# Two-layer transformer block: later weights loaded behind the q/k stacks, each head's products on one half of the array's rows, zero products in ten steps

### What does this kernel compute?

```python
# x: (16, 256, 128); H = 16 heads of 8; core c takes sequences 2c and 2c+1
x = x + attn0(layernorm(x))      # softmax attention, heads of 8, logits scaled by 1/sqrt(8)
x = x + ffn0(layernorm(x))       # xn @ weight + pooled(xn) @ disha
x = x + attn1(layernorm(x))      # linear attention: elu+1 of q and k, state k^T v, normaliser
x = x + ffn1(layernorm(x))       # ternary fc + gated low rank, relu squared, ternary proj

def attn0(x):
    q, k, v = heads(Wq, bq), heads(Wk, bk), heads(Wv, bv)      # (N, 16, S, 8)
    att = softmax(einsum('nhsd,nhtd->nhst', q, k) * SCALE)
    y = einsum('nhst,nhtd->nhsd', att, v)
    return y.reshape(N, S, D) @ Wp.T + bp

def bitlinear(x, w_latent):
    scale = clip(mean(abs(w_latent), axis=1, keepdims=True), 1e-5, None)
    tern = clip(round(w_latent / scale), -1, 1)
    return x @ (tern * scale).T
```

### What does the change do?

- k_stack has one copy. Each head's logits and scores use the 48 (50 with the maximum rows) rows of its own half of the array; the memsets of the stacks are gone, and the maximum rows go in two DMAs per group, two rows each.
- The loads of w3, w4, w2 and xT (512, 41, 904 and 256 KB) are issued in step 11, behind the stack reads of sequence 1, which move from step 7 to step 11. The stack reads of sequence 0 are issued ahead of the last four part writes of sequence 1, not behind.
- Centring of the weights and the low-rank product move from steps 6, 9 and 11 to 33 and 34, and GpSimd's weight work to steps 22 and 26.
- The 12 zero products in step 9 become one ahead of the logits in each of steps 10 to 19, and nine more in the start.

```diff
-MAX_ROWS = slice(ROWS, ROWS + 4)
+MAX_ROWS = 2
-STAY_WARM = 12
+WARM_STEPS = 20
-BESIDE = [("split", 1), ("stack", 0), ("stack", 1), ("pooled", 0), ("consts", 0), ("centre", 0), ("centre", 1), ("lowrank", 0),
-          ("v", 1), ("scales", 0), ("stay_warm", 0)]
-BESIDE_AT = (0, 0, 7, 0, 2, 6, 9, 11, 12, 18, 9)
+BESIDE = [("stack", 0), ("split", 1), ("stack", 1), ("load_fc", 0), ("load_rest", 0), ("consts", 0), ("v", 1), ("scales", 0), ("fc_signs", 0),
+          ("pooled", 0), ("x_bp", 0), ("tern", 0), ("proj_signs", 0), ("tern", 1), ("centre", 0), ("lowrank", 0)]
+BESIDE_AT = (0, 0, 11, 11, 11, 2, 9, 22, 22, 26, 26, 26, 26, 26, 33, 34)
...
-             [("warm_up", 0), ("stats", 0), ("apply", 0), ("stats", 1), ("qk", 0), ("apply", 1), ("direct", 0), ("split", 0),
+             [("warm_up", 0), ("stats", 0), ("apply", 0), ("fill", 2), ("stats", 1), ("qk", 0), ("fill", 5), ("apply", 1), ("fill", 2), ("direct", 0), ("split", 0),
...
-        k_stack = [sb(f"k_stack{n}", [P, 2, PAIRS, S], BF16) for n in per_seq]
+        k_stack = [sb(f"k_stack{n}", [P, PAIRS, S], BF16) for n in per_seq]
-        centre_bank = score_bank[0:2]
+        centre_bank = max_bank[2]
-        def set_q(engine, n):
-            return engine.memset(q_stack[n][:, :, :].bitcast(F32), 0.0)
-        def set_k(engine, n, half):
-            return engine.memset(k_stack[n][:, half].bitcast(F32), 0.0)
+        def product_rows(half):
+            return slice(half * HALF, half * HALF + ROWS)
+        def max_rows(half):
+            return slice(half * HALF + ROWS, half * HALF + ROWS + MAX_ROWS)
+        def all_rows(half):
+            return slice(half * HALF, half * HALF + ROWS + MAX_ROWS)
...
@@ SyncE
+            def ones_for_max(n):
+                for half in range(2):
+                    sp.dma_start(k_stack[n][max_rows(half)], face_max).then_inc(stack_in[n], 16)
             sp.dma_start(x_sb[0][:, :, :], x[0]).then_inc(x_in[0], 16)
             sp.dma_start(x_sb[1][:, :, :], x[1]).then_inc(x_in[1], 16)
-            sp.dma_start(w3_sb[:, :], w3).then_inc(w3_in, 16)
-            sp.dma_start(w4_sb[:, :], w4).then_inc(w4_in, 16)
-            sp.dma_start(w2_sb[:, :], w2).then_inc(w2_in, 16)
-            sp.dma_start(xT_sb[:, :, :], xT).then_inc(xT_in, 16)
+            for n in per_seq:
+                ones_for_max(n)
+            def load_fc(_):
+                sp.dma_start(w3_sb[:, :], w3).then_inc(w3_in, 16)
+                sp.dma_start(w4_sb[:, :], w4).then_inc(w4_in, 16)
+            def load_rest(_):
+                sp.dma_start(w2_sb[:, :], w2).then_inc(w2_in, 16)
+                sp.dma_start(xT_sb[:, :, :], xT).then_inc(xT_in, 16)
...
-                    sp.dma_start(k_stack[n][rows, half], src[1, half]).then_inc(stack_in[n], 16)
+                    sp.dma_start(k_stack[n][rows], src[1, half]).then_inc(stack_in[n], 16)
...
-                sp.dma_start(q_stack[n][MAX_ROWS, first:first + GROUP // 2, :], neg_maxT[:, g, :]).then_inc(max_rows_in[g], 16)
+                for half in range(2):
+                    sp.dma_start(q_stack[n][max_rows(half), first:first + GROUP // 2, :],
+                                 neg_maxT[MAX_ROWS * half:MAX_ROWS * (half + 1), g, :]).then_inc(max_rows_in[g], 16)
@@ GpSimd
-            set_stacks(0, [0])
+            for n in per_seq:
+                pool.memset(v_hat[n][:, :, :, :, :], 0.0).then_inc(v_pads, 1)
...
@@ VectorE
-            set_k(nc.vector, 0, 1).then_inc(set_by_dve, 1)
...
@@ TensorE
+            def centre(_):
+                pe.wait_ge(pooled_done, 1)
+                pe.wait_ge(max_done, N * H)
+                for half in range(2):
+                    ins = nc.tensor.matmul(centre_bank[:, half_of(half)], w2c("centre"), w2c("ffn", 4 * P)[:, half_of(half)], start=True, stop=True)
+                ins.then_inc(centre_mm, 1)
...
-                return nc.tensor.matmul(out_cols, q_stack[n][:, j, tile_of(t)], k_stack[n][:, half, j, :], start=True, stop=True)
+                return nc.tensor.matmul(out_cols, q_stack[n][product_rows(half), j, tile_of(t)], k_stack[n][product_rows(half), j, :], start=True, stop=True)
...
-                        pe.wait_ge(centred_done, 2)
-                        pe.wait_ge(fbv_done, 1)
...
-                return nc.tensor.matmul(score_bank[e % RING][:, tile_of(t, S)], k_stack[n][:, half, j, tile_of(t)], q_stack[n][:, j, :],
+                return nc.tensor.matmul(score_bank[e % RING][:, tile_of(t, S)], k_stack[n][all_rows(half), j, tile_of(t)], q_stack[n][all_rows(half), j, :],
...
             def core(m, e):
+                if m is not None and DIRECT <= m < WARM_STEPS:
+                    pe.wait_ge(max_done, m - RING + 1)
+                    nc.tensor.matmul(max_bank[m % RING][:, :], blank[:, 0:P], blank[:, :], start=True, stop=True)
...
-            def stay_warm(_):
-                pe.wait_ge(max_done, DIRECT - 1)
-                idle_products(STAY_WARM)
```

More of the change, by code:

```diff
@@ L252, in two_layer_kernel @@
         table_in = sem("table_in")
-        set_by_pool = [sem(f"set_by_pool{n}") for n in per_seq]
-        set_by_dve = sem("set_by_dve")
         max_rows_in = [sem(f"max_rows_in{g}") for g in range(n_groups)]
@@ L292, in two_layer_kernel @@
         PART_WRITES = 2 * 3
-        STACK_READS = 5
+        STACK_READS = 6
         def w1c(name, width=P):
@@ L320, in run_plan @@
                         stages[name](n)
-        def set_q(engine, n):
-            return engine.memset(q_stack[n][:, :, :].bitcast(F32), 0.0)
-        def set_k(engine, n, half):
-            return engine.memset(k_stack[n][:, half].bitcast(F32), 0.0)
-        POOL_SETS = [2, 3]
-        DVE_SETS = 1
+        def product_rows(half):
[4 more added lines that the diff above has]
+            return slice(half * HALF, half * HALF + ROWS + MAX_ROWS)
         block = ctx.enter_context(nc.Block())
@@ L352, in split @@
                 if n == 0:
-                    ones_for_max(0)
                     for part in range(3):
@@ L359, in split @@
                         write_parts(1, part)
[L361 to L366, removed]
             def stack(n):
-                if n == 0:
-                    ones_for_max(1)
                 sp.wait_ge(parts_out[n], 16 * PART_WRITES)
@@ L374, in stack @@
                 for half in range(2):
-                    rows = slice(half * HALF, half * HALF + ROWS)
-                    sp.dma_start(k_stack[n][rows, half], src[1, half]).then_inc(stack_in[n], 16)
+                    rows = product_rows(half)
+                    sp.dma_start(k_stack[n][rows], src[1, half]).then_inc(stack_in[n], 16)
                     sp.dma_start(q_stack[n][rows], src[0, half]).then_inc(stack_in[n], 16)
@@ L387, in store @@
                 sp.dma_start(out[n], x4[n][:, :, :]).then_inc(out_done, 16)
-            run_plan(stages={"split": split, "stack": stack, "send_max": send_max, "out": store})
+            run_plan(stages={"split": split, "stack": stack, "load_fc": load_fc, "load_rest": load_rest, "send_max": send_max, "out": store})
             sp.wait_ge(out_done, 16 * N)
@@ L418, in inv_std, with pooled @@
                 return stage
-            def pooled():
+            def pooled(_):
                 pool.wait_ge(w2_in, 16)
@@ L425, in pooled, with scales @@
                 pool.tensor_scalar(w2c("bk1", 2 * P), w2c("bk1", 2 * P), 1.0, None, ALU.add).then_inc(bias_one_done, 1)
-            def scales():
+            def scales(_):
                 pool.wait_ge(abs_done, 2)
@@ L434, in scales, with over, under, fc_signs @@
                 pool.tensor_scalar(neg_half[:, :], row_scale[:, :], -0.5, None, ALU.mult).then_inc(half_done, 1)
-            def ternary():
-                pool.wait_ge(half_done, 2)
[L439 to L448, removed]
+            def over(m, c, cols):
+                src = w3_sb[:, m * HID:(m + 1) * HID][:, cols]
+                pool.tensor_scalar(tern_pos[:, m, cols], src, half_scale[:, c:c + 1], row_scale[:, c:c + 1], ALU.is_gt, ALU.mult).then_inc(tern_signs, 1)
+            def under(m, c, cols):
+                src = w3_sb[:, m * HID:(m + 1) * HID][:, cols]
+                pool.tensor_scalar(tern_neg[:, m, cols], src, neg_half[:, c:c + 1], row_scale[:, c:c + 1], ALU.is_lt, ALU.mult).then_inc(tern_signs, 1)
+            def fc_signs(_):
+                pool.wait_ge(half_done, 2)
+                for c in range(HC):
+                    over(0, c, tile_of(c))
+                    under(0, c, tile_of(c))
+            def proj_signs(_):
+                over(1, HC, slice(0, HID))
+                under(1, HC, slice(0, HID))
+            def ternary(m):
+                pool.wait_ge(tern_signs, 2 * (HC + m))
+                pool.tensor_tensor(tern[:, m, :], tern_pos[:, m, :], tern_neg[:, m, :], ALU.subtract).then_inc(tern_done, 1)
+            def x_plus_bp(_):
                 for n in per_seq:
@@ L468, in apply @@
```

(29 more changed lines are left out.)

### What did one profiled run look like?

How to read it: one execution, slowest core, us unless ns; L and a number is a source line. 1 busy time by engine, 2 the same in 40 slices (tenths; PEclk the granted TensorE clock), 3 DMA queues, 4 the chain that set the end, 5 groups by cost and what they waited for, 6 DMA issues and landing times.

```text
span 87.6 us, 1990 instructions; the slowest of 8 cores (85.1 to 87.6 us)
## 1 busy us (share of the span) xinstructions
PE 75.2 (86%) x520; PEld 48.5 (55%) x520; DVE 58.3 (66%) x181; ACT 41.8 (48%) x96; POOL 31.1 (35%) x54
## 2 busy tenths in 40 slices
PE   2997679899991699999999699999999699697980
PEld 1333368677740387454455346544679477495770
DVE  3255989976610479999978733463853998985770
ACT  0601079982210228777876585985425444502510
POOL 5434992692000000039999990315000324000000
PEclk9999999999999858999999999999999999999999
DMA  0899929995999960000000000000000000001001
GB/s 5 165 291 257 311 96 250 188 204 119 165 150 150 141 70 0 2 0 13 2 0 2 2 7 2 0 4 0 0 7 0 0 0 0 4 4 60 0 0 60
DMA packets 7882, 5.98 MB, mean 68 GB/s; under 512 B 520, under 2 KB 7336, under 8 KB 7864
## 3 DMA queue, kind: packets, MB, share of 16 engines
q1 hardware_dynamic: 7584, 5.52, 33.2%
q10 hardware_dynamic: 288, 0.34, 1.3%
HBM read 3.99 MB, written 1.84 MB: 67 GB/s over the span
## 4 chain that ended last, share of the span: by engine, by line
PE 62%; DMA 9%; DVE 9%; SPq 8%; issue 6%; ACT 2%; DVEq 1%; ACTq 0%
PE pv_bank L962 10%; PE score_bank L923 9%; DMA q_stack<-qk_parts 9%; PE max_bank L909 8%; PE max_bank L970 7%; SPq L349 4%; PE max_bank L828 3%; PE turn_max_bank L947 3%; PE max_bank L1072 2%; PE max_bank L1017 2%; SPq L376 1%; PE score_bank L838 1%; PE score_bank L1064 1%; PE score_bank L1072 1%; DVE k_masked L650 1%
## 5 line engine op out<-in xcount | busy, mean ns | idle before, releaser
L688 DVE TENSOR_REDUCE neg_max<-max_bank 128x2 f32<-128x512 f32 x32 | 21.5, 689 | 9.1 <-PE max_bank L909 6.6
L571 ACT ACTIVATE probs<-score_bank 128x512 f32<-128x512 f32 x32 | 18.0, 590 | 8.0 <-PE score_bank L923 7.9
L923 PE MATMUL score_bank<-q_stack,k_stack 128*128 128x256 bf16 x64 | 14.1, 281 | 0.0
L909 PE MATMUL max_bank<-k_stack,q_stack 128*128 128x256 bf16 x44 | 11.0, 294 | 2.6 <-DMA q_stack<-qk_parts 2.6
L970 PE MATMUL max_bank<-blank 128*128 128x512 bf16 x30 | 9.0, 467 | 1.6 <-DVE blank L610 1.6
L962 PE MATMUL pv_bank<-probs,v_hat 128*32 128x256 f32 x128 | 10.0, 390 | 0.2 <-ACT probs L571 0.2
L908 PE MATMUL max_bank<-k_masked,q_direct 128*128 128x256 f32 x40 | 9.5, 384 | 0.3 <-DVE neg_max L688 0.3
L909 PEld LDWEIGHTS max_bank<-k_stack,q_stack 128*128 128x128 bf16 x44 | 4.4, 104 | 7.3 <-issue 6.3
L908 PEld LDWEIGHTS max_bank<-k_masked,q_direct 128*128 128x128 f32 x40 | 7.4, 190 | 1.7 <-issue 0.7
L506 ACT ACTIVATE neg_maxT<-turn_max_bank 4x512 bf16<-4x512 bf16 x8 | 4.6, 575 | 6.5 <-PE turn_max_bank L947 6.5
L923 PEld LDWEIGHTS score_bank<-q_stack,k_stack 128*128 128x128 bf16 x64 | 6.0, 101 | 2.1 <-issue 1.2
(11 more groups left out here) (220 smaller groups left out, 142.6 us busy)
## 6 DMA issues: line engine op xcount, KB each, us to landing
w_sb<-w SPq DMA_DIRECT2D x1, 904.0 KB, 9.3
qk_parts<-parts SPq DMA_DIRECT2D x4, 192.0 KB, 3.7
k_stack<-qk_parts SPq DMA_DIRECT2D x4, 192.0 KB
q_stack<-qk_parts SPq DMA_DIRECT2D x4, 192.0 KB
w_sb<-w SPq DMA_DIRECT2D x1, 512.0 KB, 6.8
qk_parts<-parts SPq DMA_DIRECT2D x4, 128.0 KB, 3.8
w_sb<-w ACTq DMA_DIRECT2D x1, 266.0 KB, 5.3
x_sb<-x SPq DMA_DIRECT2D x2, 128.0 KB, 3.9
```

The costliest lines, as they stand in the source:

```text
L571: nc.scalar.activation(probs[:, e % PROBS_RING, :], score_bank[e % RING][:, :], ACT.Exp, scale=SCALE).then_inc(exp_done, 1)
L688: nc.vector.tensor_reduce(neg_max[:, m // GROUP, :, m % GROUP], max_bank[m % RING][:, :].rearrange("p (t s) -> p t s", t=TT), AX.X, ALU.ma ...
L909: return nc.tensor.matmul(out_cols, q_stack[n][:, j, tile_of(t)], k_stack[n][:, half, j, :], start=True, stop=True)
L923: return nc.tensor.matmul(score_bank[e % RING][:, tile_of(t, S)], k_stack[n][:, half, j, tile_of(t)], q_stack[n][:, j, :], start=True, sto ...
```

### What were the times without the change?

| | |
|---|---|
| time, median of 3 runs | 90.7 us (90.48 to 92.2) |
| profiled execution, its own time | 90.22 us |
| span of the slowest core in it (core 7) | 87.6 us |
| granted TensorE clock, mean by core | 0.980 to 1.000 |
| PE busy | 75.2 us (86%) |
| DVE busy | 58.3 us (66%) |
| ACT busy | 41.8 us (48%) |
| POOL busy | 31.1 us (35%) |
| logits by stack, 44 matmuls | 294 ns each |
| maxima, 32 reductions | 689 ns each |
| exponentials, 32 | 590 ns each |
| DMA from the SyncE queue | 7584 packets, 5.52 MB |

### Did it help?

Change in run time: +13.3%.

The kernel after takes 102.23 us (median of 9 runs, 100.88 to 103.08), the kernel before 90.59 us (10 runs, 89.36 to 93.78). The ratio is 1.1326, with a 95% interval of 1.1229 to 1.1424: 11.6 us slower. The profiled execution of after took 102.43 us, and its slowest core, core 6, spans 100.9 us.

What follows compares the result with a forecast made beforehand. It took sequence 0's stack to bind where the change acts, then TensorE and VectorE nearly full, then TensorE alone. Terms -0.8 + 2.3 - 1.3 + 0.9 + 0.3 = +1.4 us, less about 0.3 tail slack, gave 91.8 us, between 87.6 and 94.6.

Steps and rivals of the forecast that it cites:

- the first stack earlier: Wait for sequence 0's stack: with 384 KB of writes moved behind its reads, it lands near 25 us, 4 us gained.
- head 16 earlier than before: Step 16 begins near 33.5 us against 34.34 before, so 0.8 us of the 4 us gained is left.
- Second stack in near 33.5 us: Ahead of head 16: sequence 1's reads, issued from about 27.5 us after waiting for step 11, land near 33.5 at 146 GB/s.
- Zero products and a fallen clock: Zero products and a clock fallen in the waits: about 0.3 us lost together.
- Overlap of the halves: Half-row products overlap with neighbours: 0.06 us a step for 16 steps, 1.0 us gained, plus 0.3 in the PE-bound stretch.
- Maxima of group 2 (heads 8 to 11) stuck behind the weights: Step 21: maxima queue behind 1.7 MB of weights until about 40.3 us, needed near 38; about 2.3 us lost.
- Centring and low rank: Centring and the low-rank product move into the PE-bound stretch, 52 to 61 us: about 0.9 us lost.

### Why was the prediction wrong?

The forecast was 91.8 us with a range up to 94.6; the time is 102.23. The forecast had the course right in kind: the first stack earlier, the second held back until step 11, and a wait for it ahead of head 16. That its direction came out is luck: the forecast was slower than before by 2.3 us of waiting for maxima stuck behind the weights, a wait that did not happen, while it had head 16 earlier than before and not later.

The main cause of the slowdown is the late second stack. Shown: with the stack reads of sequence 1 moved from step 7 to step 11 alone, the kernel before took 100.71 us against 90.11, 10.6 us of the 11.6. With them moved back in the kernel after, it took 97.8 us, 4.4 less. The two numbers differ because the costs don't add up: without the late reads the other parts of the change cost 7.7 us (97.8 against 90.11), beside them only 1.0. Of those 7.7, GpSimd's later work is 3.4 by a run; the rest was read from traces and is named below. Step by step:

- **Second stack in near 33.5 us: the term that was sized too small.** It gave the reads about 6 us from the first issue at 27.5, by bytes over 146 GB/s. On the slowest core the first of the four was issued at 29.02 and the last landed at 38.45, 9.4 us later; the four issues alone fill SyncE until 31.60. By the median of the cores head 16 began at 39.0 us, 5.1 later than before, where 0.8 earlier was forecast. That is over half of what was missed. The first stack was in at 25.4 on that core, as forecast, but by luck: its reads took 7.3 us and not 5.3, and were issued 1.0 us earlier than before, at 18.16. The kernel before had shown the length: there the four reads of the first stack took 9.8 us from the first issue to the last landing, with part writes beside them.
- **What a delay at head 16 costs behind it: left out.** The sum carried head 16's delay through unchanged. In the kernel before with the late reads alone, 4.5 us at head 16 became 9.7 at the last exponential. In that kernel GpSimd's last weight products then meet VectorE's small operations on the maxima, one of which took 2.47 us where the next one took 0.15, TensorE waited 2.8 us, and on five cores the clock fell again. From the last maximum to the last exponential that is 1.5 to 2.0 us more than before on the cores whose clock held, 3.1 to 4.2 on the five.
- **GpSimd's work at steps 22 and 26: not in the sum.** From the row scales to the inverse deviation it works for 17.4 us almost without a break (47.9 to 65.3 us by the median). It takes up the inverse deviation of sequence 0 2.2 us after its inputs are there, and TensorE waits 0.6 us for its weight sum. With the reads in step 7, doing that work earlier as well brought the time from 97.8 to 94.36 us (one execution; the four range from 94.22 to 99.88).
- **Zero products and a fallen clock, 0.3 us together: far too little.** After had a first spell of 10.2 to 20.5 us at half clock on every core, before one of 3.4 us on some. The wait at 23 to 26 us has lost its 12 zero products: with them put back, the fall moved from about 26 to about 33 us. And products on half of the rows alone in the kernel before went with a spell of 10.2 us instead of 3.4 on each core on which it came near 30 us. What the spell costs by itself is smaller than it looks, since TensorE waits for the stack through much of it, and the 12 zero products put back brought no time (94.34 against 94.36 us, one execution each). Behind that wait, from head 16 to head 20, after loses 1.5 us more, and there the loss goes with the zero products that the change puts ahead of the logits, once the clock has fallen: on the slowest core three of them stand in the chain with 0.54 us each, 1.62 in all, while the kernel before with half-row products and none of these zero products passes the same steps in 3.7 us at half clock as at full, as does the kernel before itself. No run takes them out of the kernel after.
- **Overlap of the halves, 1.3 us in all: about right where the clock holds, and lost here.** On cores whose clock held, half rows alone brought the kernel before from head 16 to its end in 50.9 us and not 52.6, 1.6 less; 1.5 of that lie between head 20 and the last maximum, where after gained only 0.4. Some 0.7 us of the other 1.1 are the two sums over the weights, 0.67 us each, that VectorE makes for GpSimd's row scales: with GpSimd's work earlier they left these steps, which then took 8.4 to 8.6 us at full clock and not 9.3.
- **Maxima of group 2 (heads 8 to 11) stuck behind the weights, 2.3 us of waiting: they were stuck, and nothing waited.** On the slowest core their transfer, issued from 34.27 us on, landed at 42.9 (40.3 forecast), but the step that needs them came near 46 us and not near 38. With the weights loaded at the start again and the rest as in after, head 16 began 1.0 us earlier and the time was 100.44 us, so the loads behind the stacks are not the main cause.
- **Centring and low rank, 0.9 us: too small.** The two centring products took 1.10 us and the low-rank product 0.39, 1.5 together. From the last maximum to the inverse deviation after takes 4.2 us more than before by the median; these 1.5, the wait of 0.6 us for the weight sum and the 2.2 us until GpSimd takes up the inverse deviation account for it.

What stays open: whether half-row products lengthen the spell at half clock, and why. In the kernel before they went with 10.2 us instead of 3.4; but where the fall came in the wait for the late second stack, it lasted 6.8 us on all eight cores with full rows, and also on five of eight with half rows and the 12 zero products put back. Experiments with other mixes of full and half rows weren't made. Nor was the change tried with the part writes of sequence 1 ahead of the first stack's reads again, which would show how much of the last 4 us over the kernel before hangs on them: with the reads in step 7 they were still issued 3.5 us later than before, and head 16 began 1.5 to 2.0 us later.

The Trainium skill bears on two of these points. SBUF — State Buffer, section "Who interferes with whom", says that a VectorE instruction with two SBUF inputs contends with a GpSimd one that reads SBUF, that a cast may also take the shared ports, and that the second to issue blocks until the first is done. The trace of the kernel before with the late reads alone agrees: the 2.47 us conversion, begun 0.04 us after the start of GpSimd's last two products, ended 0.03 us after the second of them; it waited for both and not for the first alone. TensorEngine Tiling (Array Packing), section "Key Properties", says that different tiles can run matmuls in parallel. After's trace agrees: at 52.28 us a logits and a score matmul on opposite halves start together, where full-row ones in before start 0.11 us apart.

### What carries over to other kernels?

When a queue issues in order, ask of each transfer that is moved behind a wait what that wait itself depends on: here the second stack was put behind a transfer that needed the first stack, and so two transfers that had overlapped came one after the other. Size such a transfer by its whole course, from the first issue to the last landing in a row of the same kind, not by bytes over a rate. And when a stretch moves by several microseconds, check what the other engines do at the new time: in the kernel before, a meeting of two engines on the same ports and a fallen clock turned 4.5 us at head 16 into 9.7 at the last exponential; in the kernel after, a long block of work on an engine that goes in order did the like. Zero products put in to keep the clock are worth the same look: once it had fallen, each took 0.54 us of a step of 1.08.

### What did the runs show of the hardware that was not expected?

A TensorE whose matmuls leave it almost no gap in the trace can stay at its lower clock of 1.2 GHz (ends of matmuls are modelled there). With half-row products in the kernel before, core 4 was busy 5.91 of the 6.00 us from 34 to 40 us at a granted clock of 0.50, and the spell lasted 10.2 us; with full rows the spell near 30 us lasted 3.4 us in the kernel before, and 6.8 us where the late stack put a wait of several microseconds into it. It isn't so in every run with half rows: with the second stack's reads in step 7, GpSimd's work early and 12 zero products in the first wait, the spell lasted 6.8 us on five cores, 10.2 on two and 17.1 on one.

At half clock the same steps cost what they are filled with. From head 16 to head 20 the kernel before took 3.7 us at full clock. At half clock half-row products alone took 3.7 us too, full-row products 5.2 (core 3 with the late reads alone), and half-row products with a zero product ahead of each step's logits 5.4 (core 6 of the kernel after).

The cores of one execution, with one program, part by the clock: in the kernel before with half-row products alone it fell near 30 us on four cores and not on the others, and their spans run from 82.6 to 88.0 us, 6%. The time of the slowest core hides a gain that half of the cores have.
